# A four-layer graph network on one core: a first meeting point that waits for fewer loads, and another split of one masking product

**Profile.** The page is one execution under the profiler, slowest core; times in us unless marked ns, Lnnn a source line. Parts: engine busy times, 40 slices in busy tenths (PEclk is TensorE's granted clock), DMA queues, the critical chain, the costliest instruction groups (busy, mean ns, idle before and its releaser), DMA issues. The chain is left out here.

```text
span 3709.1 us, 115891 instructions
## 1 busy us (share of the span) xinstructions
PE 3260.0 (88%) x47655; PEld 2835.7 (76%) x47655; DVE 2412.8 (65%) x4263; ACT 1382.6 (37%) x1592; POOL 707.7 (19%) x494
## 2 busy tenths in 40 slices
PE   4766999599859989969989979979988997997997
PEld 3665888599859979968878858867876885886886
DVE  5876995356356554447747757767776775776776
ACT  1003221233233333335534335535543543553553
POOL 0224775175036417300000000000000000000000
PEclk9886998599769999979979959969987996996998
DMA  2223662276048846527826616625643661662564
GB/s 59 110 25 89 167 167 79 61 201 193 31 130 260 265 147 188 183 76 287 295 106 223 203 49 222 211 92 183 222 156 117 217 221 59 211 221 75 203 211 151
DMA packets 239366, 590.15 MB, mean 159 GB/s; under 512 B 56532, under 2 KB 88464, under 8 KB 239140
## 3 DMA queue, kind: packets, MB, share of 16 engines
q1 hardware_dynamic: 199156, 512.82, 41.6%
q10 hardware_dynamic: 20688, 60.92, 4.6%
q0 software_dynamic: 19392, 14.56, 3.7%
HBM read 516.10 MB, written 75.83 MB: 160 GB/s over the span
## 5 line engine op out<-in xcount | busy, mean ns | idle before, releaser
L823 ACT CAST dsthot<-hot 128x1064 f32<-128x1064 bf16 (+1 forms) x484 | 650.4, 1344 | 715.6 <-PE ps L2076 399.0
L832 PEld LDWEIGHTS ps<-parts,codes 125*128 125x128 bf16 x13200 | 546.2, 99 | 194.3 <-issue 171.0
L846 PE MATMUL ps<-dsthot,msg 128*64 128x152 f32 (+1 forms) x6600 | 678.6, 299 | 9.4 <-ACT dsthot L823 6.0
L832 PE MATMUL ps<-parts,codes 125*128 125x64 bf16 (+1 forms) x13200 | 607.1, 204 | 16.1 <-SPq L982 16.1
L846 PEld LDWEIGHTS ps<-dsthot,msg 128*64 128x64 f32 (+1 forms) x6600 | 574.9, 155 | 34.9 <-ACT dsthot L823 12.1
L911 POOL DMA_INDIRECT attr_slots<-attr_in,addr x425 | 548.3, 1290 | 168.5 <-issue 128.3
L1031 DVE TENSOR_TENSOR msg<-ps,pay_on 128x896 f32<-128x896 f32 (+1 forms) x352 | 348.8, 991 | 288.8 <-PE ps L832 272.8
L832 PE MATMUL ps<-parts,hot 125*128 125x64 bf16 (+1 forms) x11550 | 418.5, 198 | 55.2 <-DVE hot L802 37.7
L832 PEld LDWEIGHTS ps<-parts,hot 125*128 125x128 bf16 x11550 | 400.8, 99 | 79.7 <-DVE hot L802 39.0
L2076 PE MATMUL ps<-dsthot,msg 128*64 128x152 f32 x5500 | 417.3, 297 | 2.2 <-DVE msg L2139 2.2
L2052 PEld LDWEIGHTS ps<-acc,parts 64*128 64x128 f32 x5500 | 344.1, 191 | 67.0 <-issue 67.0
(11 more groups left out here) (302 smaller groups left out, 3495.5 us busy)
## 6 DMA issues: line engine op xcount, KB each, us to landing
hot<-dst_hots SPq DMA_DIRECT2D x178, 494.0 KB, 5.0
hot<-dst_hots SPq DMA_DIRECT2D x178, 456.0 KB, 5.9
codes<-src_hots SPq DMA_DIRECT2D x178, 416.0 KB, 3.2
codes<-src_hots SPq DMA_DIRECT2D x178, 384.0 KB, 3.5
parts<-attr_turned SPq DMA_DIRECT2D x112, 448.0 KB, 3.6
codes<-rel_rows SPq DMA_DIRECT2D x44, 800.0 KB
pay<-pay_dram SPq DMA_DIRECT2D x244, 87.5 KB, 4.2
codes<-src_rows SPq DMA_DIRECT2D x22, 800.0 KB
```

The costliest lines, as they stand in the source:

```text
L823: return nc.scalar.copy(dsthot[:, s, 0:b1 - b0, :], dst16[q][:, b0 * WIN:b1 * WIN].rearrange("p (n w) -> p n w", w=WIN))
L832: m = nc.tensor.matmul(where(b - b0), hot_tile(r, b), table[:, b, k, r * width:(r + 1) * width], start=(r == 0 and k == 0), stop=(r == mas ...
L846: m = nc.tensor.matmul(o, lhs(b - b0), dsthot[:, s, b - b0, :], start=begin, stop=end)
```

**Starting point.**

| what | value |
|---|---|
| time, median of 3 runs | 3716.08 us (3715.99 to 3717.63) |
| the profiled execution, its own time | 3710.97 us |
| span of the profiled execution | 3709.1 us |
| TensorE matmul busy | 3260.0 us, 88% of the span |
| VectorE busy | 2412.8 us, 65% |
| ScalarE busy | 1382.6 us, 37% |
| GpSimd busy | 707.7 us, 19% |
| first block ends, second begins | about 23.2 us into the span |
| third block begins | about 54.7 us |
| placing stage, first product to the last copy out of PSUM | 123.9 to 253.5 us |

**Reference program.**

```python
h = jnp.maximum(_layernorm(x, axis=-1), 0.0)
x = x + _L0_gnn_ref(h, edge_weight, ..., src, dst, edge_type_3)    # two GRU rounds, three relations
h = jnp.maximum(_layernorm(x, axis=-1), 0.0)
x = x + _L1_gnn_ref(h, edge_index, edge_weight, ...)               # two signed GCN layers
h = jnp.maximum(_layernorm(x, axis=-1), 0.0)
x = x + _L2_gnn_ref(h, edge_index, edge_weight1, ...)              # two spline convolutions
h = jnp.maximum(_layernorm(x, axis=-1), 0.0)
x = x + _L3_gnn_ref(h, edge_index, edge_attr_32, ...)              # five edge-gated rounds
```

**Patch.** In the first block, `x` and the constants count on two new semaphores (`x_loaded`, `consts_loaded`), and ScalarE no longer waits for them, so the block ends on the edges' loads and the set-up work. Ten of the small loads are issued at the start of the second block instead. There, VectorE waits for `x` before the normalisation, and TensorE turns the weights, ScalarE copies them and VectorE combines the biases at the end, after a wait for `consts_loaded`. In the placing stage GpSimd multiplies fields 0 to 2 and VectorE field 3 alone.

```diff
@@ first block, scalar
-                act.dma_start(x[:], ...).then_inc(loads2, 16)
-                act.dma_start(wrel[:], ...).then_inc(loads2, 16)
+                act.dma_start(x[:], ...).then_inc(x_loaded, 16)
+                act.dma_start(wrel[:], ...).then_inc(consts_loaded, 16)
...
-                act.dma_start(gb[:, 0:1], a["L0_gnn_gamma"].unsqueeze(1)).then_inc(loads2, 16)
-                act.dma_start(gb[:, 1:2], a["L0_gnn_beta"].unsqueeze(1)).then_inc(loads2, 16)
-                n = 9
-                for k, s in enumerate("pn"):
-                    act.dma_start(w1_nat[:, k], a[f"L1_gnn_W1{s}"]).then_inc(loads2, 16)
-                    act.dma_start(w2_nat[:, k], a[f"L1_gnn_W2{s}"]).then_inc(loads2, 16)
-                    act.dma_start(b1pn[:, k], ...).then_inc(loads2, 16)
-                    act.dma_start(b2pn[:, k], ...).then_inc(loads2, 16)
-                    n += 4
-                act.wait_ge(loads2, 16 * n)
@@ second block, vector
                 v.wait_ge(ends_known, 6)
+                v.wait_ge(x_loaded, 16)
                 layer_norm_relu(v, link, x, h, h_ready)
-                link(nc.vector.tensor_tensor(b1pn[:, 0], b1pn[:, 0], b1pn[:, 1], op=ALU.subtract))
...
                 link(nc.vector.tensor_copy(span_w[:], ps[:, 5, 384:385]))
+                v.wait_ge(consts_loaded, 16 * 16)
+                link(nc.vector.tensor_tensor(b1pn[:, 0], b1pn[:, 0], b1pn[:, 1], op=ALU.subtract))
...
@@ second block, tensor: the turns of gru_nat, w1_nat and w2_nat move from behind turn_edges(1) to the end
+                pe.wait_ge(consts_loaded, 16 * 16)
...
@@ second block, scalar
+                act.dma_start(gb[:, 0:1], a["L0_gnn_gamma"].unsqueeze(1)).then_inc(consts_loaded, 16)
+                act.dma_start(gb[:, 1:2], a["L0_gnn_beta"].unsqueeze(1)).then_inc(consts_loaded, 16)
+                for k, s in enumerate("pn"):
+                    act.dma_start(w1_nat[:, k], a[f"L1_gnn_W1{s}"]).then_inc(consts_loaded, 16)
...
+                for n, k in enumerate((2, 3, 0, 4)):
+                    act.wait_ge(edges_turned, n + 2)
+                    nc.scalar.copy(edge_columns(k), turned_columns(k)).then_inc(edges_kept, 1)
+                norm_tiles_act(act, x, h, ACT.Relu, h_ready)
                 act.wait_ge(weights_turned, 1)
...
@@ placing stage, vector
-                        nc.vector.tensor_tensor(masked[c % 2][:, 2:4], tile_hot[:, c].unsqueeze(1).to_broadcast([TP, 2, CT, TB]),
-                                                edge[:, 2:4, c, :].unsqueeze(3).to_broadcast([TP, 2, CT, TB]),
+                        nc.vector.tensor_tensor(masked[c % 2][:, 3:4], tile_hot[:, c].unsqueeze(1).to_broadcast([TP, 1, CT, TB]),
+                                                edge[:, 3:4, c, :].unsqueeze(3).to_broadcast([TP, 1, CT, TB]),
                                                 op=ALU.mult)
@@ placing stage, gpsimd
-                        shape = [TP, 2, CT, TB]
-                        nc.gpsimd.tensor_tensor(masked[c % 2][:, 0:2], tile_hot[:, c].unsqueeze(1).to_broadcast(shape),
-                                                edge[:, 0:2, c, :].unsqueeze(3).to_broadcast(shape),
+                        shape = [TP, 3, CT, TB]
+                        nc.gpsimd.tensor_tensor(masked[c % 2][:, 0:3], tile_hot[:, c].unsqueeze(1).to_broadcast(shape),
+                                                edge[:, 0:3, c, :].unsqueeze(3).to_broadcast(shape),
                                                 op=ALU.mult).then_inc(masked_ready, 1)
```

More of the change, by code:

```diff
@@ L235, in gnn_kernel @@
         pe_seen = sem("pe_seen")
+        x_loaded = ctx.enter_context(nc.semaphore("x_loaded"))
+        consts_loaded = ctx.enter_context(nc.semaphore("consts_loaded"))
         ahead_loaded = ctx.enter_context(nc.semaphore("ahead_loaded"))
@@ L310, in _ @@
             def _(act):
-                act.dma_start(x[:], a["x"].rearrange("(p b) c -> p b c", b=TB)).then_inc(loads2, 16)
-                act.dma_start(wrel[:], a["L0_gnn_weight"].rearrange("r d e -> d r e")).then_inc(loads2, 16)
+                act.dma_start(x[:], a["x"].rearrange("(p b) c -> p b c", b=TB)).then_inc(x_loaded, 16)
+                act.dma_start(wrel[:], a["L0_gnn_weight"].rearrange("r d e -> d r e")).then_inc(consts_loaded, 16)
                 act.wait_ge(cleared, 1)
-                act.dma_start(gru_nat[:, 0], a["L0_gnn_w_ih"].rearrange("(g d) e -> d g e", g=3)).then_inc(loads2, 16)
@@ L315, in _ @@
-                act.dma_start(gru_nat[:, 1], a["L0_gnn_w_hh"].rearrange("(g d) e -> d g e", g=3)).then_inc(loads2, 16)
+                act.dma_start(gru_nat[:, 0], a["L0_gnn_w_ih"].rearrange("(g d) e -> d g e", g=3)).then_inc(consts_loaded, 16)
+                act.dma_start(gru_nat[:, 1], a["L0_gnn_w_hh"].rearrange("(g d) e -> d g e", g=3)).then_inc(consts_loaded, 16)
                 bi, bh = a["L0_gnn_b_ih"].unsqueeze(0), a["L0_gnn_b_hh"].unsqueeze(0)
                 act.wait_ge(dve_done, 2)
-                act.dma_start(b_rz[D:D + 1, :], bi[:, 0:2 * D]).then_inc(loads2, 16)
@@ L319, in _ @@
-                act.dma_start(w_hh[D:D + 1].rearrange("p g e -> p (g e)"), bh).then_inc(loads2, 16)
-                act.dma_start(b_in[:], bcast_rows(a["L0_gnn_b_ih"][2 * D:3 * D], TP)).then_inc(loads2, 16)
-                act.dma_start(gb[:, 0:1], a["L0_gnn_gamma"].unsqueeze(1)).then_inc(loads2, 16)
-                act.dma_start(gb[:, 1:2], a["L0_gnn_beta"].unsqueeze(1)).then_inc(loads2, 16)
-                n = 9
-                for k, s in enumerate("pn"):
-                    act.dma_start(w1_nat[:, k], a[f"L1_gnn_W1{s}"]).then_inc(loads2, 16)
-                    act.dma_start(w2_nat[:, k], a[f"L1_gnn_W2{s}"]).then_inc(loads2, 16)
-                    act.dma_start(b1pn[:, k], bcast_rows(a[f"L1_gnn_b1{s}"], TP)).then_inc(loads2, 16)
-                    act.dma_start(b2pn[:, k], bcast_rows(a[f"L1_gnn_b2{s}"], TP)).then_inc(loads2, 16)
-                    n += 4
@@ L330, in _ @@
-                act.wait_ge(loads2, 16 * n)
+                act.dma_start(b_rz[D:D + 1, :], bi[:, 0:2 * D]).then_inc(consts_loaded, 16)
+                act.dma_start(w_hh[D:D + 1].rearrange("p g e -> p (g e)"), bh).then_inc(consts_loaded, 16)
+                act.dma_start(b_in[:], bcast_rows(a["L0_gnn_b_ih"][2 * D:3 * D], TP)).then_inc(consts_loaded, 16)
         rejoin()
@@ L432, in _ @@
                 v.wait_ge(edges_turned, 1)
-                nc.vector.tensor_copy(edge_columns(1), turned_columns(1)).then_inc(edges_kept, 1)
-                v.wait_ge(edges_kept, 1)
+                link(nc.vector.tensor_copy(edge_columns(1), turned_columns(1)))
                 for k, op in enumerate((ALU.min, ALU.max)):
@@ L470, in _ @@
                 link(nc.vector.tensor_copy(span_w[:], ps[:, 5, 384:385]))
+                v.wait_ge(consts_loaded, 16 * 16)
+                link(nc.vector.tensor_tensor(b1pn[:, 0], b1pn[:, 0], b1pn[:, 1], op=ALU.subtract))
+                link(nc.vector.tensor_tensor(b2pn[:, 0], b2pn[:, 0], b2pn[:, 1], op=ALU.subtract))
+                v.wait_ge(act_done, 3)
+                link(nc.vector.tensor_tensor(w_hh[D:D + 1, 0:2, :], w_hh[D:D + 1, 0:2, :],
+                                             b_rz[D:D + 1, :].rearrange("p (g e) -> p g e", g=2), op=ALU.add))
             @block.gpsimd
@@ L486, in _ @@
                 turn_edges(1)
[L487 to L496, removed]
                 for k in (2, 3):
@@ L516, in _ @@
                                  stop=True).then_inc(span_spread, 1)
+                pe.wait_ge(consts_loaded, 16 * 16)
+                for m in (0, 1):
+                    for g in range(3):
+                        t = nc.tensor.transpose(ps[0:D, 6, (3 * m + g) * D:(3 * m + g + 1) * D],
+                                                gru_nat[:, m, g, :], ident[0:D, 0:D])
+                t.then_inc(weights_turned, 1)
+                for k in range(2):
+                    nc.tensor.transpose(ps[0:D, 7, k * 128:(k + 1) * 128], w1_nat[:, k, :], ident[:, :])
+                for k in range(2):
+                    t = nc.tensor.transpose(ps[:, 7, 256 + k * D:256 + (k + 1) * D], w2_nat[:, k, :], ident[0:D, 0:D])
+                t.then_inc(weights_turned, 1)
             @block.scalar
             def _(act):
+                act.dma_start(gb[:, 0:1], a["L0_gnn_gamma"].unsqueeze(1)).then_inc(consts_loaded, 16)
+                act.dma_start(gb[:, 1:2], a["L0_gnn_beta"].unsqueeze(1)).then_inc(consts_loaded, 16)
+                for k, s in enumerate("pn"):
+                    act.dma_start(w1_nat[:, k], a[f"L1_gnn_W1{s}"]).then_inc(consts_loaded, 16)
+                    act.dma_start(w2_nat[:, k], a[f"L1_gnn_W2{s}"]).then_inc(consts_loaded, 16)
+                    act.dma_start(b1pn[:, k], bcast_rows(a[f"L1_gnn_b1{s}"], TP)).then_inc(consts_loaded, 16)
+                    act.dma_start(b2pn[:, k], bcast_rows(a[f"L1_gnn_b2{s}"], TP)).then_inc(consts_loaded, 16)
+                for n, k in enumerate((2, 3, 0, 4)):
```

(4 more changed lines are left out.)

**Effect.** The edit hardly moved the run time (+0.27%).

The median rose from 3715.58 us to 3726.4 us (20 executions of each; the 3716.08 us above is the median of three of them), a ratio of 1.0027 with a 95% interval of 1.0019 to 1.0035, or about 10 us (7 to 13). Single executions of the kernel before lay between 3710 and 3731 us, those of the changed one between 3718 and 3739 us. The profiled executions lie near opposite ends of these spreads: 3710.97 us before and 3739.32 us after, with spans of 3709.1 and 3737.4 us. Their difference of 28 us is therefore not the effect; the stages have to be compared one by one.

The account below looks back on a forecast made before the run. The change was taken to act in the first 260 us alone, with SyncE's loads and store chain, then VectorE and GpSimd in turn, setting the time: -3.5 and +6.5 us sum to +3, giving 3719 us, between 3712 and 3725.

Parts of the forecast that it names:

- VectorE and GpSimd do not run beside each other: Placing stage: the 5.51 us cadence is a sum of GpSimd's 1.7 us, VectorE's mask product and the compare.
- the way to the other side: Placing stage: GpSimd's longer product hides behind VectorE's compare, gaining -11.5 us; kernel 3701 us; faster by over 0.2% given 0.13.
- +0.3 us a chunk, times 21: +6.5 us: Placing stage: three fields cost GpSimd +0.86 us a chunk, VectorE's half product saves about 0.55.
- First part: -3.5 us: First block's end: meeting point about 2.8 us earlier, edges perhaps landing about 1 us sooner, a guess.
- If the moved loads delay the late constants' store: Second block: ten moved loads compete with SyncE's chain, the first part is worth nothing; kernel 3723 us.
- Sum: +3 us: Whole kernel: meeting point and placing stage together, under a tenth of a per cent, 3719 us; within 0.2% given 0.68.

**Why the prediction was wrong.**

**The main cause of the measured slowdown** is the new split of the masking products. In the placing stage each of 22 chunks of edges needs a product of four fields, shared between VectorE and GpSimd, a compare on VectorE and 40 passes on TensorE, and there VectorE and GpSimd take turns. A field on GpSimd costs about 0.85 us (1.72 us for two fields, 2.57 for three), on VectorE 0.52 us (1.20 for two, 0.68 for one), and both are paid one after the other. The stage grew from 130 us (129.9, 129.9 and 130.4 in three traces with the old split) to 138 us (138.7, 138.6 and 137.8 with the new one), by 8.3 us. The earlier meeting point gave back 2.2 us (third block at 52.6 us on average with it, 54.8 without). The sum is +6.1 us, or 0.16%.

**"VectorE and GpSimd do not run beside each other": right.** With GpSimd's product of two fields done a second time for nothing, the chunk went from 5.51 to 7.19 us; with GpSimd idle and all four fields on VectorE it fell to 4.89 us, and the kernel ran at 0.9951 (0.9935 to 0.9968) of its time before. So the way to the other side, by which GpSimd's longer product hides behind VectorE's compare and the kernel takes 3701 us, was not open. The Trainium skill, under "SBUF — State Buffer", sections "Who interferes with whom" and "Summary: rules for kernel authors", says that a VectorE operation with two SBUF inputs contends with a GpSimd one that reads SBUF, and that the second to issue is fully blocked until the first finishes. The trace agrees: the compare behind GpSimd's two fields took 4.49 us instead of 2.81, behind three fields 5.33. The Trainium skill's "GPSIMD Engine Reference", section "Elementwise — side-by-side cycle accounting", gives 4497 ns on GpSimd and 2293 ns on VectorE for a float32 add of 2048 elements; scaled to a field of 500 that is an estimate of 1.10 and 0.56 us. Measured here, with one bfloat16 input, were about 0.85 and 0.52 us, which decide; the direction is the same.

**"+0.3 us a chunk, times 21: +6.5 us" for the placing stage: the chunk right, the stage under-sized; it grew by 8.3 us.** The cadence, from one compare to the next, rose by 0.33 us (5.51 to 5.84), and behind the start the stage grew as forecast: by 6.4 us from the first copy out of PSUM to the first store (115.67 to 122.10). What the product of cadence and count left out is the start. Both buffers are free there, so GpSimd makes two products before TensorE's first pass, and VectorE's compare stands behind both (start, duration, engine, line, operation; first before, then after):

```profile
123.85 4.65 POOL L689 TENSOR_TENSOR acc<-parts,codes 125x1000 f32<-125x1000 bf16 x2 [67.85 <-issue]
...
126.69 4.48 DVE L650 TENSOR_TENSOR hot<-h_t,iota 125x2560 f32<-125x2560 f32 x1
...
131.23 6.78 PE L702 MATMUL ps<-acc,hot 125*128 125x100 f32 x40 [9.92 <-DVE hot L650]
```

```profile
121.88 5.81 POOL L690 TENSOR_TENSOR acc<-parts,codes 125x1500 f32<-125x1500 bf16 x2 [68.10 <-issue]
...
125.04 5.32 DVE L651 TENSOR_TENSOR hot<-h_t,iota 125x2560 f32<-125x2560 f32 x1
...
130.42 8.01 PE L703 MATMUL ps<-acc,hot 125*128 125x100 f32 x40 [11.08 <-DVE hot L651]
```

The first pass began 7.4 us into the stage before (123.85 to 131.23) and 8.5 us after (121.88 to 130.42), +1.2 us, and the same 7.4 and 8.5 us stand in the other traces with the old and the new split. It is two GpSimd products, each a field longer (2 x 0.85 us), less the field that VectorE gave up (0.52).

The remaining 0.7 us or so lie in TensorE's granted clock and are not shown to come from the split. In this pair of traces the first 40 passes took 1.2 us longer after, because TensorE stood at the lower of its two clocks (1.2 GHz, half of 2.4) for more of them. The stretch of the first 40 passes, before, after, and with the new split alone (stretch, length, busy time by engine, granted clock, DMA share, GB/s):

```profile
131.20:138.00 6.80, 6.77 (x42) 6.77 (x43) 3.82 (x2) 0.00 (x0) 0.00 (x0) 0.68 1.02 406
```

```profile
130.40:138.40 8.00, 7.98 (x42) 7.98 (x42) 3.29 (x2) 0.00 (x0) 0.00 (x0) 0.56 1.02 408
```

```profile
133.50:139.90 6.40, 6.38 (x41) 6.39 (x42) 3.28 (x2) 0.00 (x0) 0.00 (x0) 0.71 1.02 405
```

From the first pass to the next chunk's it was 6.6, 6.6 and 7.1 us in the three traces with the old split, and 7.9, 7.8 and 6.3 with the new one. In the trace with 6.3 us a later chunk took 6.33 us instead of 4.71, which lengthened that stage by about 0.7 us.

**"First part: -3.5 us", for the earlier meeting point at the end of the first block: too much, it is -2.2.** It stood for 2.8 us that this meeting point waited for the constants alone, and a guess of about one more. The 2.8 us were read rightly and nearly all came off: the second block began at 20.5 to 20.8 us instead of 23.0 to 23.5. The guess, of edges landing sooner without the small loads beside them, failed. SyncE waited 16.2 and 16.3 us for the edges with the small loads moved away, and 15.7 to 16.5 us without; its queue moved 0.66 MB from 12 to 20.4 us either way. Of the 2.6 us that the second block was earlier on average, 2.2 were left at the third, whose start varied by 1.1 us among the kernels without this part.

**"If the moved loads delay the late constants' store", so that the first part is worth nothing: did not happen.** With the meeting point changed alone the third block began at 52.6 us and the kernel took 0.999 of its time before (0.9978 to 1.0002).

**"Sum: +3 us", 3712 to 3725 us: wrong in size and in range, right in direction.** Both terms were mis-sized to the same side, the stage by 1.8 us and the meeting point by 1.3. From the two terms as they came, +8.3 and -2.2, the sum is +6.1 us instead of +3, and the median of 3726.4 us lies outside the range. The range was also drawn around three executions within 1.6 us of each other (3715.99 to 3717.63), while 20 of the same kernel lay from 3710 to 3731 us and its median was 3715.6, 3718.6 and 3720.4 us on three occasions.

**What stays open.** The two comparisons of the whole change gave 1.0027 (1.0019 to 1.0035) and 1.0016 (1.0002 to 1.0031), about 10 and 6 us. The stages explain 6.1 us: all of the second, but about 4 us less than the first. The stores behind the placing stage do not hold these 4 us: they took 31.3 and 31.2 us with the change and 31.1 us in the second trace of the kernel before. The layers, whose code the change does not touch, took 3445.5 and 3439.1 us in the two traces with the whole change, and 3428 to 3435 us in the others. But those two executions were 12.9 and 6.4 us above the median of their kernel. If that excess is put down to the layers, which the traces do not show, both stand at 3433 us, against 3432 us in the second trace of before treated in the same way. So an effect on the layers is neither shown nor ruled out, and whether the 4 us are more than the spread of the executions was not settled.

**What to carry to other kernels.**

Before elementwise work is moved between VectorE and GpSimd, look for an operation whose record stretches by just the other's work (here 2.81 us to 4.49). Where the two take turns, the work belongs on the engine that does it in less time, and an idle share of GpSimd is worth nothing: here all fields on VectorE made the stage 15 us shorter, and a third field on GpSimd 8 us longer. A cadence times a count misses the start of a pipeline, where every buffer is filled ahead of the first consumer (1.2 us here); add that term from the timeline. For an effect of 0.2%, take the size from stages of several traces, since three close timings and one pair of traces both mislead.

**What the runs showed of the hardware that was not expected.**

The records of VectorE and GpSimd overlap on the timeline although their work does not: a product of 500 elements per partition is on record for 3.18 us beside GpSimd's, and for 0.68 us where nothing is ahead of it. Also, 250 KB more of small loads on another queue did not slow the edges' queue (0.66 MB from 12 to 20.4 us either way). And TensorE's first chunk after an idle stretch of 11.1 us took 6.3 us in one trace and 7.9 in another, at a granted clock of 0.71 and 0.56, though both kernels had the new split.
